# Splitting the first tile's load in a Swin block over eight cores: two queues, normalising on VectorE and ScalarE, bias products after the transposes

**Profiler page.** The page is one execution under the profiler, slowest core; times in us unless marked ns, Lnnn a source line. Parts: engine busy times, 40 slices in busy tenths (PEclk is TensorE's granted clock), DMA queues, the critical chain, the costliest instruction groups (busy, mean ns, idle before and its releaser), DMA issues.

```text
span 420.1 us, 11832 instructions; the slowest of 8 cores (416.4 to 420.1 us)
## 1 busy us (share of the span) xinstructions
PE 374.8 (89%) x4336; PEld 255.8 (61%) x4336; DVE 329.2 (78%) x846; ACT 267.7 (64%) x559; POOL 282.1 (67%) x347
## 2 busy tenths in 40 slices
PE   5783877759599899799999999999999999999996
PEld 2662846546357665476667666756676657766653
DVE  4579389987979989999988987897779887964601
ACT  0243335269665497664887779757886597787490
POOL 4779351287867479777499729993983389747491
PEclk9598569959989999899999999999999999999999
DMA  7960200000100220020300130003000300010011
GB/s 184 299 216 2 60 2 2 4 0 2 57 2 3 99 76 2 3 60 14 104 2 5 58 116 1 5 2 116 2 3 2 116 1 2 3 59 2 14 46 57
DMA packets 5511, 18.92 MB, mean 45 GB/s; under 512 B 704, under 2 KB 2112, under 8 KB 5456
## 3 DMA queue, kind: packets, MB, share of 16 engines
q1 hardware_dynamic: 4496, 14.15, 10.5%
q10 hardware_dynamic: 960, 4.02, 3.2%
HBM read 13.35 MB, written 4.82 MB: 43 GB/s over the span
## 4 chain that ended last, share of the span: by engine, by line
PE 58%; DVE 13%; POOL 11%; issue 9%; DMA 4%; SPq 2%; ACT 2%; DVEq 0%; POOLq 0%; ACTq 0%
PE ps L567 23%; PE ps L788 13%; PE ps L731 4%; DMA xs<-in_x_win 4%; PE ps L713 4%; PE ps L563 3%; PE ps L575 3%; PE ps L617 3%; POOL h_lo L1302 2%; PE ps L677 2%; POOL xs L1294 2%; DVE stats L1032 2%; POOL logits L1309 2%; POOL probs L1318 2%; POOL xtok L1275 1%
## 5 line engine op out<-in xcount | busy, mean ns | idle before, releaser
L1302 POOL TENSOR_TENSOR h_lo<-gelu,h_hi 128x392 f16<-128x392 f32 x96 | 89.3, 942 | 32.3 <-ACT h_hi L929 31.0
L929 ACT ACTIVATE gelu<-ps,bias 128x392 f32<-128x392 f32 x96 | 59.5, 619 | 16.0 <-PE ps L567 15.9
L1318 POOL TENSOR_TENSOR probs<-expd,row_inv 128x392 f32<-128x392 f32 x48 | 39.8, 844 | 32.5 <-DVE row_inv L1191 32.5
L929 ACT ACTIVATE h_hi<-ps,bias 128x392 f16<-128x392 f32 x96 | 59.9, 624 | 0.0
L1309 POOL TENSOR_TENSOR logits<-logits,row_max 128x392 f32<-128x392 f32 x48 | 39.9, 849 | 18.0 <-DVE row_max L1178 18.0
L788 PE MATMUL ps<-h_hi,w_hi 128*128 128x392 f16 (+1 forms) x192 | 48.4, 335 | 3.4 <-POOL h_lo L1302 3.3
L1294 POOL TENSOR_TENSOR xs<-xs,vec 128x784 f32<-128x784 f32 (+1 forms) x32 | 37.1, 1178 | 16.5 <-DMA xs<-in_x_win 15.7
L788 PE MATMUL ps<-h_hi,w_lo 128*128 128x392 f16 (+1 forms) x192 | 47.9, 330 | 0.0
L788 PE MATMUL ps<-h_lo,w_hi 128*128 128x392 f16 (+1 forms) x192 | 47.9, 330 | 0.0
L1253 POOL TENSOR_TENSOR rstd<-var,power_sb 98x4 f32<-98x4 f32 (+1 forms) x24 | 29.9, 1245 | 25.1 <-DVE less L1043 25.0
L937 ACT ACTIVATE expd<-logits 128x392 f32<-128x392 f32 x48 | 24.4, 528 | 22.4 <-POOL logits L1309 21.3
(11 more groups left out here) (145 smaller groups left out, 1044.1 us busy)
## 6 DMA issues: line engine op xcount, KB each, us to landing
xs<-in_x_win SPq DMA_DIRECT2D x8, 588.0 KB, 5.1
out_dram<-xs SPq DMA_DIRECT2D x7, 588.0 KB, 2.9
xtok<-in_x_tok ACTq DMA_DIRECT2D x6, 588.0 KB
xtok<-in_x_tok SPq DMA_DIRECT2D x2, 588.0 KB
score_bias<-in_mask SPq DMA_DIRECT2D x3, 392.0 KB, 11.7
out_dram<-xs SPq DMA_DIRECT2D x3, 196.0 KB, 1.9
stage<-in_w_fc SPq DMA_DIRECT2D x1, 576.0 KB, 17.2
stage_a<-in_w_a SPq DMA_DIRECT2D x1, 480.0 KB, 12.1
```

Of the source, the lines that this page charges most:

```text
L929: act.activation(tile, bank("f", i, m)[:, 0:T], ACT.Gelu, bias=bias[:, BF1 + j:BF1 + j + 1], scale=1.0 / W_SCALE).then_inc(done, 1)
L1302: pool.tensor_tensor(h_lo[par][:, j, :], gelu[:, i % HT, :], h_hi[par][:, j, :], ALU.subtract).then_inc(low_done, 1)
L1318: pool.tensor_tensor(probs[:, par, p].rearrange("p g b n -> p (g b) n")[:, :, 0:N], expd[:, n % PH, :].rearrange("p (w n) -> p w n", n=N), ...
```

**Starting point.**

| what | value |
|---|---|
| time, median of 3 | 420.62 us |
| the profiled execution's own time | 421.9 us |
| its span on the slowest core | 420.1 us (all cores 416.4 to 420.1) |
| PE busy | 374.8 us (89%) |
| DVE, POOL, ACT busy | 329.2, 282.1, 267.7 us |
| PE busy from 0 to 45 us | 28.6 us, as 5.41 + 7.29 + 8.76 + 7.11 |
| PE busy from 100 to 400 us | 287.1 us |
| PE's longest waits | 7.6 us for POOL, 5.5 us for ACT, 4.4 us for a DMA |
| mean granted TensorE clock | 0.943 |

**Computes.**

```python
x = transpose(x, (0, 2, 3, 1)); shortcut = x
xw = windows(roll(_ln(x, norm1_g, norm1_b), (-3, -3)))         # (B*64, 49, 192)
qkv = (xw @ qkv_w.T + qkv_b).reshape(-1, 49, 3, 6, 32)
attn = einsum('bnhd,bmhd->bhnm', q * SCALE, k) + rpb[None] + mask
out = einsum('bhnm,bmhd->bnhd', softmax(attn), v) @ proj_w.T + proj_b
x = shortcut + unroll(out)
h = gelu(_ln(x, norm2_g, norm2_b) @ fc1_w.T + fc1_b, approximate=False)
x = transpose(x + h @ fc2_w.T + fc2_b, (0, 3, 1, 2))
```

**Change tried.** The first pair's tokens are loaded in two halves, one on SP's queue and one on ScalarE's, with a mean, variance and inverse for each half. VectorE normalises the first half and ScalarE the second, in place of GpSimd and VectorE. The products for the biases of queries, keys and values go behind the first pair's transposes, with 26 + 8 products of zeros around them instead of 16 + 8 + 8. The mask table is split by kind: the plain one comes before the second pair's tokens and is added to straight after the first inverses, the other one is loaded later and added to behind the third pair's normalisation. ScalarE loads an activation table at the start. All ranks, the spare PSUM banks and a few assumed times of plan() have new numbers, so the order on each engine is a new one throughout.

```diff
-WARM_UPS = (16, 8, 8)
+WARM_UPS = (26, 8)
...
-TURN_START = (-90137, -29857, -90206, 111779, 145058, 256436, 372807, 542552)
+TURN_START = (-163466, -123576, -89230, -38955, 11211, 44500, 119217, 141648)
...
-    "statistics_1": ("dve", 4, 520, 1100079), "deviation_1": ("dve", 1, 900, -1311481),
-    "inverse_1": ("pool", 1, 1300, 836098),
-    "normalise_1": ("pool", 4, 970, -2025424),
-    "to_channels_1": ("pe", 3, 340, -634336),
...
-    "project": ("pe", 2, 1700, -1156573), "shortcut": ("pool", 2, 1200, -182),
...
+    "statistics_1": ("dve", 4, 520, 884352), "deviation_1": ("dve", 1, 900, -4030706),
+    "inverse_1": ("pool", 1, 1300, 967690),
+    "normalise_1": ("pool", 4, 970, -2383648),
+    "to_channels_1": ("pe", 3, 340, -838577),
...
+    "project": ("pe", 2, 1700, -969334), "shortcut": ("pool", 2, 1200, -1676039),
...
@@ -97,15 +97,16 @@
            ("shortcut", 1): 800, ("add_fc2_bias", 0): 1500, ("add_fc2_bias", 1): 800}
 
 TRANSFERS = {"statistics_1": 3500, "shortcut": 7000}
-ARRIVAL = {("statistics_1", 0): 4300, ("statistics_1", 1): 9000, ("shortcut", 0): 16000,
+ARRIVAL = {("statistics_1", 0): 4300, ("statistics_1", 1): 12000, ("shortcut", 0): 16000,
            ("shortcut", 1): 19000, ("shortcut", 2): 21000}
 
-SETUP = {("normalise_1", NPAIR - 1, 0): 2200, ("normalise_1", 1, 0): 5900,
-         ("to_channels_1", 2, 0): 1500, ("queries_keys_45_hi", 1, 0): 2200, ("scores", 1, 0): 2600,
+SETUP = {("normalise_1", NPAIR - 1, 0): 1800, ("normalise_1", NPAIR // 2 - 1, 0): 3500,
+         ("inverse_1", 0, 0): 4800, ("normalise_1", NPAIR - 1, 2): 2800,
+         ("to_channels_1", 2, 0): 4000, ("queries_keys_45_hi", 1, 0): 2200, ("scores", 1, 0): 2600,
          ("biased", 2, 0): 300, ("row_maxima", 1, 0): 2500, ("exponent", 1, 0): 1000,
          ("projected", 2, 0): 1200}
 
-DVE_LENGTH, TABLE_LENGTH, HANDOVER = 560, 1400, 200
+DVE_LENGTH, ACT_LENGTH, TABLE_LENGTH, HANDOVER = 800, 820, 1400, 200
 
 TABLES = {"exponent": "load_exp", "activate": "load_gelu"}
 
@@ -197,13 +198,15 @@
            for step, reads in READS.items() for i in range(STEPS[step][1]) for tile in reads(i)}
 BANKS = 8
 
-SPARE = {"qk": 2, "ql": 1, "v": 3, "s": 2, "o": 1, "ny": 3, "f": 1, "r": 2}
-
-
-def on_dve(step, i, s):
-
-
-    return (step, s) in (("normalise_1", 0), ("normalise_2", PAIRS - 1)) and i >= NPAIR // 2
+SPARE = {"nt": 2, "qk": 3, "ql": 1, "v": 3, "s": 2, "o": 2, "yt": 2, "ny": 2, "f": 3}
+
+
+def moved(step, i, s):
+
+
+    if (step, s) == ("normalise_1", 0):
+        return "dve" if i < NPAIR // 2 else "act"
+    return "dve" if (step, s) == ("normalise_2", PAIRS - 1) and i >= NPAIR // 2 else None
 
 
...
@@ -462,12 +468,16 @@
             return [(f2_sum, 3, i + 1)]
 
         order, BANK, BEFORE, *_ = plan()
+        BIAS_TILE = next(tile for tile in BANK
+                         if BEFORE[tile] is None and (tile[0], tile[2]) not in (("nt", 0), ("qk", 0)))
 
         def bank(kind, i, s):
             return ps[:, BANK[kind, i, s], :]
 
         def wait_bank(kind, i, s):
 
+            if (kind, i, s) == BIAS_TILE:
+                nc.tensor.wait_ge(bias_ready, 1)
             if BEFORE[kind, i, s] is not None:
                 other, j, pair = BEFORE[kind, i, s]
                 for semaphore, per, count in emptied(other, j, pair):
@@ -498,6 +508,11 @@
 
         block = ctx.enter_context(nc.Block())
 
+        def load_first(eng, half):
+
+            part = slice(half * NPAIR // 2, (half + 1) * NPAIR // 2)
+            eng.dma_start(xtok[0][:, part, :], x_tok[0][:, part, :]).then_inc(first_loaded[half], 16)
+
         def load_tokens(eng, s):
 
             slot = s % TOK_TILES
@@ -523,17 +538,19 @@
                 return [slice(i, i + 1) for i in range(3)] if s == PAIRS - 1 else [slice(0, 3)]
 
 
-            load_tokens(sp, 0)
+            load_first(sp, 0)
+            sp.dma_start(ident_sb[:, :], ident).then_inc(ident_in, 16)
             sp.dma_start(stage_b[:, 0:OF1], w_b[:, 0:OF1]).then_inc(qkv_in, 16)
-            sp.dma_start(ident_sb[:, :], ident).then_inc(ident_in, 16)
-            load_tokens(sp, 1)
             sp.dma_start(rpb_sb[:, :], rpb).then_inc(bias_table_in, 16)
             for p in range(PH):
-                sp.dma_start(score_bias[:, :, p, :], mask).then_inc(bias_table_in, 16)
+                sp.dma_start(score_bias[:, 0, p, :], mask[:, 0]).then_inc(bias_table_in, 16)
+            load_tokens(sp, 1)
             for stage, src in ((stage_a, w_a), (stage_b, w_b)):
                 sp.dma_start(stage[:, OF1:NWT], src[:, OF1:NWT]).then_inc(late_in, 16)
             load_channels(0)
             sp.dma_start(stage_2[:, :], w_fc2).then_inc(fc2_in, 16)
+            for p in range(PH):
+                sp.dma_start(score_bias[:, 1, p, :], mask[:, 1]).then_inc(late_table_in, 16)
             for s in range(1, X_TILES):
                 load_channels(s)
             for s in range(PAIRS):
@@ -623,14 +640,14 @@
                     pe.wait_ge(ident_in, 16)
                 to_channels("nt", t, i, xtok[t % TOK_TILES], norm1, nt_full)
                 if t == 0 and i == 2:
-                    warm_up(WARM_UPS[2])
+                    warm_up(WARM_UPS[1])
+                    pe.wait_ge(vec_in, 16)
+                    pe.wait_ge(qkv_in, 32)
+                    biases(bank(*BIAS_TILE)[:, T:], OQ, BF1, BETA1)
+                    pe.wait_ge(qkv_ready, 1)
 
             def queries_keys(t, i):
 
-                if t == 0 and i == 0:
-
-                    pe.wait_ge(bias_ready, 1)
-                    pe.wait_ge(qkv_ready, 1)
                 pe.wait_ge(xn_hi, 4 * t + 4)
                 pe.wait_ge(xn_lo, 4 * t + 4)
                 for n in (2 * i, 2 * i + 1):
@@ -794,10 +811,6 @@
 
 
             warm_up(WARM_UPS[0])
-            pe.wait_ge(vec_in, 16)
-            pe.wait_ge(qkv_in, 32)
-            biases(bank("qk", 0, 0)[:, T:], OQ, BF1, BETA1)
-            warm_up(WARM_UPS[1])
             stages = {"to_channels_1": to_channels_1, "queries_keys": queries_keys,
                       "queries_keys_45": queries_keys_45, "values": values, "scores": scores,
                       "turn_probs": turn_probs, "attend": attend, "project": project,
@@ -832,6 +846,21 @@
             def fc2_weights_hi():
                 act.wait_ge(fc2_in, 16)
                 act.activation(w2_hi[:, :], stage_2[:, :], ID, scale=W_SCALE).then_inc(fc2_hi, 1)
+
+            def first_table():
+
+                act.wait_ge(consts_ready, 1)
+                act.activation(warm[:, 3:4], warm[:, 0:1], ID)
+
+            def normalise_1(t, g):
+
+                act.wait_ge(rstd1_ready, 2)
+                for par in range(2):
+                    part, i = xtok[0][:, g, C * par:C * par + C], 2 * g + par
+                    act.activation(part, part, ID, bias=shift1[0:TG, i:i + 1],
+                                   scale=rstd1[0:TG, i:i + 1]).then_inc(norm1, 1)
+                if g == NPAIR - 1:
+                    qkv_weights_hi()
 
             def normalise_2(u, g):
 
@@ -953,8 +982,8 @@
                 act.activation(warm[:, at + 1:at + 2], warm[:, 0:1], (ACT.Exp, ACT.Gelu)[at]
                                ).then_inc(table_loaded[at], 1)
 
-            qkv_weights_hi()
-            stages = {"normed_hi_1": normed_hi_1, "queries_keys_hi": queries_keys_hi,
+            first_table()
+            stages = {"normalise_1": normalise_1, "normed_hi_1": normed_hi_1, "queries_keys_hi": queries_keys_hi,
                       "queries_keys_45_hi": queries_keys_45_hi, "values_act": values_act,
                       "exponent": exponent, "probs_first": probs_first, "attended_hi": attended_hi,
                       "normalise_2": normalise_2, "normed_hi_2": normed_hi_2, "load_exp": load_exp,
@@ -1019,12 +1048,22 @@
 
             def statistics_1(t, g):
 
-                if g == 0:
-                    dve.wait_ge(tok_loaded[t % TOK_TILES], 16 * (t // TOK_TILES + 1))
+                if t == 0:
+                    dve.wait_ge(first_loaded[g // 2], 16)
+                elif g == 0:
+                    dve.wait_ge(tok_loaded[t % TOK_TILES], 16 * ((t - 1) // TOK_TILES + 1))
                 for par in range(2):
                     last = dve.bn_stats(stats1[0:TG, 2 * g + par, :],
                                         xtok[t % TOK_TILES][:, g, C * par:C * par + C])
                 last.then_inc(stat1_chain, 1)
+                if t == 0 and g == 1:
+                    first_deviation(0)
+
+            def first_deviation(half):
+
+                dve.wait_ge(stat1_chain, 2 * half + 2)
+                deviation(slice(4 * half, 4 * half + 4), stats1, mv1, var1, less1, aggr1, var1_ready,
+                          half)
 
             def statistics_2(u, g):
                 dve.wait_ge(x1t_full, 4 * u + g + 1)
@@ -1045,9 +1084,13 @@
 
             def deviation_1(t, i):
 
+                if t == 0:
+                    first_deviation(1)
+                    gains()
+                    return
```

(109 more changed lines are left out.)

**Effect.** New time over old: 1.0089, so slower.

The changed kernel takes 424.49 us, median of 5 runs (422.90 to 424.91), against 420.62 us before (419.93 to 420.82): 1.0089 times as long, 95% interval 1.0064 to 1.0115. The profiled execution took 424.7 us. Their medians leave out three runs in which the cores of one die were slowed (436.33, 440.03 and 464.90 us).

What follows compares the result with a forecast made beforehand. TensorE was taken to bound the kernel, with two waits in the first 45 us. From 420.62 us before, 0 to 1 us for the start and a small unpriced gain for the new order gave 419 us, range 411 to 425.

Steps and rivals of the forecast that it cites:

- That the start's gain is not on the path that sets the end: First pair's start: first queries product 2 to 5 us earlier, but off the path setting the end; worth 0 to 1 us.
- The first queries product: TensorE's start on the first pair: expected at 20 to 24 us instead of 25.75, after transposes at about 15 us.
- That TensorE's transposes of the second pair's tokens would come at 42 to 44 us again, with more idle time before them: TensorE's second early wait: GpSimd's shortcuts still first, gate again 42 to 44 us, idle growing by what the start saved.
- That the new order from there on brings a small gain, some us either way: From the second pair's transposes to the end: unpriced by the rows, allowed a small gain, some us either way.
- The rival by which the kernel gets slower: Channels about 1 us later, 2.7 us table work delaying third pair's softmax: some 424 us; slower by over 0.2%, chance 0.36.

**Why the prediction was wrong.**

The forecast was 419 us with faster likelier than slower; the kernel is 3.9 us slower. The main cause is the new fixed order on ScalarE: one step, its copy of the keys of the first pair's third head group (the last two of six heads) with the MLP weights' high halves behind it, stands behind the second pair's normalised channels, and VectorE and the third group's scores wait for it. With that one step put back ahead the kernel took 416.44 us where the kernel before took 420.34, so the step's place cost about 7.8 us and turned a gain of 3.9 into a loss of 3.9.

- **That the start's gain is not on the path that sets the end** held: no run shows a gain from the start at the end. The size that it was given, 0 to 1 us, did not: with the changed start and the order of before the kernel was 2.0 us slower than before, and with the second half of the mask table added early in that kernel still 1.1 us. The first queries product came at 21.82 instead of 25.75 us, inside the forecast of 20 to 24 (the transposes at 12.64 us, where about 15 was estimated), and 2.9 of these 3.9 us were gone by the first values product, because on the profiled core most of the queries' products ran at the lower clock, 0.53 us each instead of 0.33 (the granted clock from 20 to 30 us was 0.61, before 0.87).
- **That TensorE's transposes of the second pair's tokens would come at 42 to 44 us again, with more idle time before them**, was off. They came at 40.05 us (43.12 before; the medians of the eight cores are 39.2 and 41.0), with 5.33 us of idle instead of 7.56. GpSimd's order was as read, shortcuts first. But its eight normalisations took 3.88 instead of 5.79 us on the profiled cores: before, the first two took 1.27 and 1.36 instead of 0.50 us beside VectorE's low halves of the MLP weights, which the misplaced step now held back (on the median core 3.88 instead of 4.16 us). With that step and two steps of VectorE put ahead they took 5.87 us again on the slowest core, and the transposes came at 42.56 us there. The rest, 1.15 us, is that GpSimd's normalisations began at 36.12 instead of 37.27 us, as the second pair's channels landed 0.68 us earlier and the third pair's no longer kept it waiting for 0.70 us.
- **That the new order from there on brings a small gain, some us either way** is the step that failed. It was put as one term without a place, though it held two large parts of opposite sign: from 100 to 400 us TensorE idles 5.2 us less than before (with the changed start under the old order it idles 15.2 us there, so this gain is the new order's), and from 45 to 70 us 9.7 us more. The rows it rested on were of TensorE and GpSimd; what cost was a change in ScalarE's order, where a step ready at 34.7 us was put behind a wait that ends at 41 us.
- **The rival by which the kernel gets slower**, 424 us by channels that land 1 us later and 2.7 us of table work in the third pair's softmax, gave the right time by luck, with half a reason. The channels landed no later (29.06 against 29.74 us). The table did cost: with it added early, behind the first pair's shortcut bias, the kernel was 2.4 us faster than the change. Its price fell where the sum had not looked, in a VectorE product that GpSimd's unbroken row of 9 us held up, and so in the second pair's scores; and the larger cost, the misplaced step, was not in it.

What stays open: what the table's late place costs beside the step put ahead (1.3 us) and under the old order (0.9 us), as both differences lie within the intervals. Adding it early has a price of its own in all three kernels: it waits for a late mask that lands at 27.6 to 29.2 us, the shortcuts behind it wait too, and the second pair's transposes come 1.4 to 2.1 us later by the medians of the eight cores. Open is also why the changed start is slower under the old order even with the early table, and what the lower clock in the first queries' products costs at the end; neither was tried by itself.

**What to carry to other kernels.**

Where every engine has a fixed order, a re-ranking is not one term of noise. Go through each engine for steps that were moved behind a wait of another pair, and see what stands behind them; a copy of 0.6 us, with some 2 us of weights behind it, cost about 8 us in the wrong place here. A gain at the start is worth what is left of it at the next point where an engine waits for other work, and that point may move for a reason that has nothing to do with the start.

**What the runs showed of the hardware.**

A VectorE product of fp16 in SBUF (128 x 784, 0.42 us where nothing holds it up) can wait for a whole row of GpSimd instructions, not for one: it took 7.2 us while GpSimd worked without a gap from 60.0 to 69.0 us, and with the table's three instructions taken out of that row the pair of products took 4.7 instead of 7.6 us. The Trainium skill, page "SBUF — State Buffer", section "Who interferes with whom", says that VectorE in a two-port mode and GpSimd take one shared pair of ports as a lock for a whole instruction, and that the later one blocks fully. The traces agree that it blocks; the wait here lasted over ten instructions of GpSimd. It does not always last to the end of the row: in the kernel before, such a product took 1.69 us and got in ahead of the last of GpSimd's eight normalisations, which then took 0.67 instead of 0.50 us. What decides between the two is not shown.

It goes the other way too, and with what VectorE does: eight normalisations on GpSimd took 3.88 us beside an idle VectorE, and also beside the row maxima and the waiting product from 60.0 us on, but 5.8 to 5.9 us where VectorE's low halves of the MLP weights (two operands of 128 x 768 from SBUF) ran beside the first of them.
